# A fused attention and expert block: the first head's low half moved off VectorE, per-group work moved between steps, four output slots

### What does this kernel compute?

```python
def xattn(q, k, v, mask, Wq, Wk, Wv, Wo, heads=16):      # 128 sequences of 64 rows, width 128
    qh, kh, vh = proj_heads(q, Wq), proj_heads(k, Wk), proj_heads(v, Wv)
    probs = softmax(einsum('bhqd,bhkd->bhqk', qh, kh) + mask)
    return merge_heads(einsum('bhqk,bhkd->bhqd', probs, vh)) @ Wo

def ffn(x, Wg, bg, W1, b1, W2, b2):                      # 8 experts, 2 per row
    w, idx = top_k(softmax(x @ Wg + bg), 2); w = w / sum(w)
    comb = sum(one_hot(idx, 8) * w)
    y = relu(x @ W1[e] + b1[e]) @ W2[e] + b2[e]          # for each expert e
    return sum(comb[e] * y[e])

x = x + tanh(g_xattn) * xattn(layernorm(x), ctx, ctx, mask, Wq, Wk, Wv, Wo)
x = x + tanh(g_ffn) * ffn(layernorm(x), Wg, bg, W1, b1, W2, b2)
```

### What was edited?

Of the two heads of a step, the first gets its low half another way: TensorE adds the negative of the high half into the bank with one more matmul by a minus identity, and ScalarE copies the remainder out. The second head's is left to VectorE. The transposes of a group's inputs stand in the middle of a step, behind the scores, and the context's two steps earlier. Statistics, roots, shifts and the routing's exponential stand a step (or a place in a step) away from what they read. The expert outputs in SBUF have four slots in place of two, the rows and weights of a unit share one semaphore, which is waited for before the rows are turned, and the store of a finished group stands a step later.

```diff
-NW, NR, NG = 6, 3, 4
+NW, NR, NY, NG = 6, 3, 4, 4
...
+            def queries_rest(g, h):                       # TensorE
+                pe.wait_ge(s_q_high, g * H + h + 1)
...
+                pe.matmul(bk("Q", g, h)[:, :].rearrange("p (b q) -> p b q", b=GB), minus_ident[:, :],
+                          qH[:, g % 2, 2 * j + g2, :, h2, :], start=False, stop=True,
+                          skip_group_check=True).then_inc(s_q_rest, 1)
...
             def turn_slots(n):
-                pe.wait_ge(*unit_rows_in(n))
+                pe.wait_ge(*unit_loaded(n))
...
             def hidden(n):
-                pe.wait_ge(*unit_weights_in(n))
...
                 if within(s, B):
                     scores(s)
+                if i == 4 and within(g + 1, GROUPS):
+                    transposes("ctxT", g + 1, ctx_raw[:, (g + 1) % 2], ctx_loaded(g + 1), s_ctxT)
+                if i == 6 and within(g + 2, GROUPS):
+                    transposes("xT", g + 2, xhat, (s_ln[0]["rows"], g + 3), s_xT)
+                if i == 7 and within(g - 1, GROUPS):
+                    transposes("x2T", g - 1, x2hat[:, (g - 1) % 2], (s_ln[1]["rows"], g), s_x2T)
+                if within(g + 1, GROUPS):
+                    queries_rest(g + 1, 2 * i)
                 if within(s - 2, B):
                     transpose_probs(s - 2)
...
                     expert_out(unit_at(s - 2))
-                if i == 6 and within(g + 2, GROUPS):
-                    transposes("xT", ...)
-                if i == 6 - sooner and within(g + 1, GROUPS):
-                    transposes("ctxT", ...)
-                if i == 7 and within(g - 1, GROUPS):
-                    transposes("x2T", ...)
...
+            def queries_rest_low(g, h):                   # ScalarE
+                act.wait_ge(s_q_rest, g * H // 2 + h // 2 + 1)
+                act.activation(qL[:, g % 2, 2 * j + g2, :, h2, :], bk("Q", g, h)[:, :]...,
+                               ACT.Copy).then_inc(s_q_low[0], 1)
...
             def expert_rows(n):
-                if n >= 2:
-                    act.wait_ge(*unit_stored(n - 2))
-                act.activation(y_rows[:, n % 2]...
+                if n >= NY:
+                    act.wait_ge(*unit_stored(n - NY))
+                act.activation(y_rows[:, n % NY]...
...
                     mask_into_bank(s + 1)
+                if i == 1 and within(g - 2, GROUPS):
+                    act.wait_ge(s_gshift, g - 1)
+                    act.activation(expo[:, :, :], expo[:, :, :], ACT.Exp).then_inc(s_gate_exp, 1)
                 if within(g + 1, GROUPS):
                     queries_high(g + 1, 2 * i + 1)
+                    queries_rest_low(g + 1, 2 * i)
...
-                if i == 6 - sooner and within(g + 1, GROUPS):
+                if i == 4 and within(g + 1, GROUPS):
                     ...transposed_high("ctxT", ...)
...
-                if i == 5 and within(g - 1, GROUPS):
+                if i == 6 and within(g - 1, GROUPS):
                     ln_rows(1, ...)
-                if i == 0 and within(g - 2, GROUPS):
-                    act.wait_ge(s_gshift, g - 1)
-                    act.activation(expo[:, :, :], expo[:, :, :], ACT.Exp).then_inc(s_gate_exp, 1)
...
-                if within(g + 1, GROUPS):                 # VectorE, first thing of its step's softmax work
-                    queries_low(g + 1, 2 * i)
...
-                    if i == 3 - sooner:
+                    if i == 2 - sooner:
                         ln_stats(0, g + 2, ...)
-                    if i == 4 - sooner:
                         ln_aggr(0, g + 2)
                         ln_var(0, g + 2)
-                    if i == 5 - sooner:
+                    if i == 4 - sooner:
                         ln_shift(0, g + 2)
...
+                if within(g + 2, GROUPS) and i == 3 - sooner:    # GpSimd, now first in its step
+                    reciprocal_root(0, g + 2)
+                if within(g - 1, GROUPS) and i == 5:
+                    reciprocal_root(1, g - 1)
...
-                if combine_at(s - 3) is not None and combine_at(s - 3) % GT == GT - 1:
-                    store(combine_at(s - 3) // GT)
+                if combine_at(s - 4) is not None and combine_at(s - 4) % GT == GT - 1:
+                    store(combine_at(s - 4) // GT)
```

More of the change, by code:

```diff
@@ L73 @@
 COMBINE_STEP = combine_steps()
-FIRST, LAST = -GB, COMBINE_STEP[-1] + 4
+FIRST, LAST = -GB, COMBINE_STEP[-1] + 5
 def within(i, n):
@@ L109, in flamingo_block @@
         before16 = sb("before16", [P, P], F16)
+        minus_ident = sb("minus_ident", [P, P], F16)
         tri = sb("tri", [P, E, E])
@@ L186, in flamingo_block @@
         rest = rows_at + NR * 2 * D
-        arena = sb("arena", [P, max(rest + 2 * 2 * D + NG * 2 * D, E * 3 * HID)])
+        arena = sb("arena", [P, max(rest + (NY + NG) * 2 * D, E * 3 * HID)])
         ring = arena[:, 0:NW * WPACK]
@@ L191, in flamingo_block @@
         slot_rows = arena[:, rows_at:rest].rearrange("p (r t f) -> p r t f", r=NR, t=2)
-        y_rows = arena[:, rest:rest + 4 * D].rearrange("p (b t d) -> p b t d", b=2, t=2)
-        got = arena[:, rest + 4 * D:rest + 4 * D + NG * 2 * D].rearrange("p (r k d) -> p r k d", r=NG, k=2)
+        y_rows = arena[:, rest:rest + NY * 2 * D].rearrange("p (b t d) -> p b t d", b=NY, t=2)
+        got = arena[:, rest + NY * 2 * D:rest + (NY + NG) * 2 * D].rearrange("p (r k d) -> p r k d", r=NG, k=2)
         halves16 = arena[:, 0:E * 2 * HID].bitcast(F16).rearrange("p (e f) -> p e f", e=E)
@@ L226, in flamingo_block @@
         s_x2_back = [sem(f"x2_back{i}") for i in range(2)]
-        s_rows_in = [sem(f"slot_rows_in{i}") for i in range(NR)]
-        s_w_in = [sem(f"expert_in{i}") for i in range(NW)]
-        s_y_stored = [sem(f"y_stored{i}") for i in range(2)]
+        s_unit_in = [sem(f"slot_rows_and_expert_in{i}") for i in range(NW)]
+        s_y_stored = [sem(f"y_stored{i}") for i in range(NY)]
         s_store = [sem(f"stored{i}") for i in range(2)]
@@ L234, in flamingo_block @@
         s_wpe, s_xT, s_ctxT, s_x2T = sem("weights_pe"), sem("xT"), sem("ctxT"), sem("x2T")
+        s_q_rest, s_minus = sem("q_rest"), sem("minus_ident")
         s_q, s_v, s_scores, s_pt, s_pv, s_wo = (sem(n) for n in ("q", "v", "scores", "pt", "pv", "wo"))
@@ L287, in scattered, with unit_loaded @@
             return s_scatter[g % 2], 16 * 2 * GT * (g // 2 + 1)
[L289 to L293, removed]
+        def unit_loaded(n):
+            return s_unit_in[n % NW], 32 * (n // NW + 1)
         def unit_stored(n):
-            return s_y_stored[n % 2], 16 * (n // 2 + 1)
+            return s_y_stored[n % NY], 16 * (n // NY + 1)
         score_bank, turn = bank[:NSCORE], bank[NSCORE:]
@@ L350, in queries @@
                              (xtH[:, g % 2, :], xtL[:, g % 2, :])).then_inc(s_q, 1)
+            def queries_rest(g, h):
+                pe.wait_ge(s_q_high, g * H + h + 1)
+                if g == 0 and h == 0:
+                    pe.wait_ge(s_minus, 2)
+                j, h2, g2 = h // 4, h % 4 // 2, h % 2
+                pe.matmul(bk("Q", g, h)[:, :].rearrange("p (b q) -> p b q", b=GB), minus_ident[:, :],
+                          qH[:, g % 2, 2 * j + g2, :, h2, :], start=False, stop=True,
+                          skip_group_check=True).then_inc(s_q_rest, 1)
             def values(t, g2):
@@ L511, in _ @@
                 g, i = s // GB, s % GB
-                sooner = 2 if s < 0 else 0
                 if within(g + 1, GROUPS):
@@ L536, in _ @@
                     expert_out(unit_at(s - 2))
-                if i == 6 and within(g + 2, GROUPS):
-                    transposes("xT", g + 2, xhat, (s_ln[0]["rows"], g + 3), s_xT)
-                if i == 6 - sooner and within(g + 1, GROUPS):
-                    transposes("ctxT", g + 1, ctx_raw[:, (g + 1) % 2], ctx_loaded(g + 1), s_ctxT)
-                if i == 7 and within(g - 1, GROUPS):
-                    transposes("x2T", g - 1, x2hat[:, (g - 1) % 2], (s_ln[1]["rows"], g), s_x2T)
         @block.scalar
@@ L556, in queries_high @@
                                ACT.Copy).then_inc(s_q_high, 1)
+            def queries_rest_low(g, h):
+                act.wait_ge(s_q_rest, g * H // 2 + h // 2 + 1)
+                j, h2, g2 = h // 4, h % 4 // 2, h % 2
+                act.activation(qL[:, g % 2, 2 * j + g2, :, h2, :], bk("Q", g, h)[:, :].rearrange("p (b q) -> p b q", b=GB),
+                               ACT.Copy).then_inc(s_q_low[0], 1)
             def transposed_high(name, g, high, after, freed, count):
@@ L598, in expert_rows @@
                 act.wait_ge(s_y, n + 1)
-                if n >= 2:
-                    act.wait_ge(*unit_stored(n - 2))
-                act.activation(y_rows[:, n % 2].rearrange("p t d -> p (t d)"), bk("y", n)[:, 0:2 * D], ACT.Copy,
+                if n >= NY:
+                    act.wait_ge(*unit_stored(n - NY))
+                act.activation(y_rows[:, n % NY].rearrange("p t d -> p (t d)"), bk("y", n)[:, 0:2 * D], ACT.Copy,
```

(24 more changed lines are left out.)

### What does the profiler show before the change?

How to read it: one execution, slowest core, us unless ns; L and a number is a source line. 1 busy time by engine, 2 the same in 40 slices (tenths; PEclk the granted TensorE clock), 3 DMA queues, 4 the chain that set the end, 5 groups by cost and what they waited for, 6 DMA issues and landing times.

```text
span 1157.8 us, 33893 instructions
## 1 busy us (share of the span) xinstructions
PE 894.8 (77%) x12236; PEld 692.8 (60%) x12236; DVE 866.0 (75%) x2033; ACT 735.5 (64%) x1529; POOL 694.7 (60%) x795
## 2 busy tenths in 40 slices
PE   5799888888878797888998877798898777666620
PEld 4466556566556675666776656676676666455520
DVE  3899889898989797989898968889897856432210
ACT  3887877777686776776877666677776653333310
POOL 3144364656555354453548887844458888588786
PEclk9999999999999999999999989999999988788875
DMA  7368655656466765444555556544556665677841
GB/s 172 101 185 250 170 149 156 170 142 182 124 186 187 195 179 127 108 127 107 136 129 136 140 134 155 143 115 98 134 133 162 164 177 154 176 213 223 235 132 41
DMA packets 248646, 177.94 MB, mean 154 GB/s; under 512 B 37009, under 2 KB 230049, under 8 KB 248481
## 3 DMA queue, kind: packets, MB, share of 16 engines
q1 hardware_dynamic: 240288, 158.98, 51.9%
q0 software_dynamic: 8192, 16.79, 5.5%
HBM read 78.04 MB, written 64.09 MB: 123 GB/s over the span
## 4 chain that ended last, share of the span: by engine, by line
POOL 22%; DVE 18%; PE 12%; issue 10%; ACT 6%; DMA 2%; SPq 1%; DVEq 0%; POOLq 0%; ACTq 0%
POOL arena L1028 8%; PE bank L90 3%; PE bank L92 3%; PE bank L91 3%; POOL arena L1038 3%; POOL slots L1015 3%; DVE row_max L936 2%; DVE otL L954 2%; POOL x_back L1041 2%; POOL x_back L1043 2%; POOL ptL L1080 2%; DVE hidL L909 2%; POOL prob L1086 1%; DMA slots<-arena 1%; DVE qL L736 1%
## 5 line engine op out<-in xcount | busy, mean ns | idle before, releaser
L1080 POOL TENSOR_TENSOR ptL<-pt,ptH 128x512 f16<-128x512 f32 x128 | 148.6, 1161 | 286.5 <-ACT pt L660 285.8
L736 DVE TENSOR_TENSOR qL<-bank,qH 128x512 f16<-128x512 f32 x256 | 174.3, 684 | 52.3 <-ACT qH L555 50.1
L555 ACT ACTIVATE qH<-bank 128x512 f16<-128x512 f32 x256 | 153.2, 600 | 49.5 <-PE bank L92 47.9
L1086 POOL TENSOR_TENSOR prob<-prob,row_inv 128x512 f32<-128x512 f32 x128 | 134.7, 1053 | 39.2 <-DVE row_inv L942 39.0
L1015 POOL DMA_INDIRECT slots<-x2hat,slot x128 | 128.2, 1001 | 38.7 <-issue 30.4
L1028 POOL DMA_INDIRECT arena<-slots,slot x128 | 124.1, 969 | 37.2 <-issue 25.9
L90 PE MATMUL bank<-xtH,aH 128*128 128x512 f16 x256 | 99.8, 390 | 33.5 <-DVE hidL L909 21.8
L90 PE MATMUL bank<-ptH,vdH 128*128 128x64 f16 x1024 | 116.9, 199 | 6.2 <-DVE x L897 3.2
L384 PE MATMUL bank<-ident,prob 128*128 128x128 f32 x512 | 83.7, 287 | 45.7 <-POOL prob L1086 28.7
L91 PE MATMUL bank<-ptL,vdH 128*128 128x64 f16 x1024 | 117.2, 200 | 0.0
L92 PE MATMUL bank<-ptH,vdL 128*128 128x64 f16 x1024 | 117.1, 199 | 0.0
(11 more groups left out here) (165 smaller groups left out, 3363.2 us busy)
## 6 DMA issues: line engine op xcount, KB each, us to landing
arena<-expert_weights SPq DMA_DIRECT2D x99, 352.0 KB
slots<-zeros SPq DMA_DIRECT2D x60, 512.0 KB, 3.4
vdH<-vH SPq DMA_DIRECT2D x256, 64.0 KB
vdL<-vL SPq DMA_DIRECT2D x256, 64.0 KB
arena<-slots SPq DMA_DIRECT2D x99, 128.0 KB
slots<-arena SPq DMA_DIRECT2D x99, 128.0 KB
x_raw<-in_x SPq DMA_DIRECT2D x16, 256.0 KB, 4.5
ctx_raw<-in_ctx SPq DMA_DIRECT2D x16, 256.0 KB, 4.6
```

The costliest lines, as they stand in the source:

```text
L555: act.activation(qH[:, g % 2, 2 * j + g2, :, h2, :], bk("Q", g, h)[:, :].rearrange("p (b q) -> p b q", b=GB), ACT.Copy).then_inc(s_q_high, 1)
L736: dve.tensor_tensor(qL[at], bk("Q", g, h)[:, :].rearrange("p (b q) -> p b q", b=GB), qH[at], ALU.subtract).then_inc(s_q_low[h % 2], 1)
L1080: pool.tensor_tensor(ptL[:, b % 2, :], pt[:, b % 2, :], ptH[:, b % 2, :], ALU.subtract).then_inc(s_pt_low, 1)
L1086: pool.tensor_tensor(p, p, row_inv[:, b % NPB, :].unsqueeze(2).to_broadcast([P, JG, S]), ALU.mult).then_inc(s_normal, 1)
```

### How fast was the old version?

| | before |
|---|---|
| median of the timed runs | 1157.11 us |
| profiled execution, its own time | 1159.49 us |
| its span | 1157.8 us |
| TensorE matmul busy | 894.8 us (77%) |
| VectorE busy | 866.0 us (75%) |
| ScalarE busy | 735.5 us (64%) |
| GpSimd busy | 694.7 us (60%) |

### Did it help?

New time over old: 0.994, so faster.

The changed kernel takes 1150.64 us (median of 11 runs, 1148.28 to 1155.08); beside it the kernel before took 1157.54. The ratio is 0.994 (95% interval 0.9923 to 0.9956): faster by 0.6%, 7 us, where 62 us were forecast. The profiled execution has a span of 1149.4 us.

A forecast was written before the change was run, and what follows sets the result against it. VectorE's lateness was taken to set much of the attention step, with TensorE the limit after the change. Gains of 45, 8 and 9 us, 62 in all, from 1157 gave about 1095 us, between 1060 and 1140.

The forecast's parts named there:

- the new way to the first head's low half: Attention steps: 684 ns less VectorE work per step makes each of 128 steps 0.35 us shorter, 45 us in all.
- the moved per-group work: Work done once per group: sheds waits, such as ScalarE's 46.0 us for the routing's shift, mostly slack; 8 us counted.
- the output slots: End of the kernel: four slots remove ScalarE's 72.1 us wait, but loads and GpSimd then set the pace; 9 us counted.
- VectorE's busy time as what sets the step: Attention steps: VectorE falls from about 6.1 to 5.4 us per step, TensorE becomes the limit, step 6.75 us.
- VectorE's lateness: Attention steps: TensorE's weight loads wait 52.7 us for banks VectorE frees late; sets much of the 7.1 us step.
- The way to the other side: Attention steps: ScalarE's remainder copy delays its others, TensorE waits 0.3 us more per step, 1180 us; slower given 0.11.

### Why was the prediction wrong?

**What the measured 0.6% is made of.** The forecast was 62 us less: 45 from the new way to the first head's low half (one of the two subtractions of each step taken from VectorE, and a matmul on TensorE and a copy on ScalarE in its place), 8 from the moved per-group work, 9 from the output slots. The main cause of the miss is the first. With the rest of the change and without the new way the kernel takes 1141.64 us, 15 less than the 1156.70 of the kernel before; with the new way it takes 1150.64, so that it costs 9 us where 45 were to be gained. Both of these kernels contain a second loss. The moved transpose of the context made a wait on TensorE, and with the context's low half made before the layer norm's small operations on VectorE, and all else as changed, the kernel takes 1127.64 us, 23 less.

**The step that failed: VectorE's busy time as what sets the step.** The prediction took 88 us from VectorE, found TensorE next in load, supposed that it would then be busy 93% of the time, and counted 0.35 us less in each of 128 steps, 45 us. Made alone in the kernel before, the move made it slower, 1177.11 us against 1156.70, and in the changed kernel TensorE stayed at 85% (170.64 of 200 us). The prediction read VectorE's lateness from TensorE's waits of 52.7 us for the low half of the experts' hidden values. They did not go with VectorE's load: they were 45.3 us with the move alone, and 13.4 with the rest of the change and without the move. VectorE was the busiest engine next to TensorE, but the subtraction taken away stood ahead of the values' low half, which must wait for ScalarE's high half. Alone, the move raised that wait from 9.0 to 77.8 us; in the changed kernel it is 66.7, and with the subtraction put back 9.2. The subtraction was done in the shadow of a wait, and the busy share doesn't tell such work from work that isn't. This shows why nothing was gained; why the move costs time is another question, taken up below.

**A nearly full VectorE: the sign fits, the reason is not shown.** In the first 47 steps, which have no expert units, and once the per-group waits were gone, VectorE was busy 190.40 of 200 us; there the move gave 8.0 us. In the last 80, at 175.79 of 200, it cost 15.2. The page "Perfetto Trace Analysis" of the Trainium skill, in its section Optimizing Scalar/DVE Operations, says that moving work from VectorE to ScalarE may make sense if VectorE is saturated. The trace agrees in the sign of both stretches, but 6.5 of the 8.0 us lie in one step of the group, in which TensorE's wait for the bank of the transposed context fell from 13.3 to 7.0 us over these groups. So most of that gain is one wait in each group, and not every step made shorter.

**The way to the other side was named, but priced as unlikely.** The prediction said that ScalarE's copy would come behind TensorE's work, free banks later and make TensorE wait, and gave 1180 us for it. Such a wait can be made: with that copy three operations later on ScalarE the kernel took 1216.28 us, and the product of probabilities and values started 0.10 us after the copy had freed its bank. But it is not what the changed kernel pays: TensorE's idle time before that product is 10.7 us there, and 11.0 with both subtractions on VectorE. Nor is it the added matmul's own wait for ScalarE, 3.2 us in all. One more matmul of the same size on TensorE, with no wait, took 1144.19 us against 1141.64, so by the medians some 6.5 of the 9 us are more than TensorE's columns. What they are stays open. In the last 80 steps TensorE is busy 12.1 us longer than with both subtractions on VectorE (532.46 us against 520.33) and idle 3.1 longer, at granted clocks of 0.96 and 0.95; ScalarE's added time alone was not tried.

**The per-group work was mis-sized, 8 us for 15.** The prediction called most of ScalarE's 46.0 us of waiting for the routing's shift slack. But in the fifth step of each group (counted from zero) before, ScalarE stood for the layer norm's shift (3.85 us in one of them), and VectorE and TensorE then stood about 2 us each for ScalarE; without expert units that step took 10.90 us where its neighbours took 5. It takes 5.94 in the changed kernel. The waits of ScalarE for the layer norm's and the routing's shifts fell from 50.0 and 46.0 us to 11.3 and 9.1. The 15 us are all of the change but the new way to the low half, with the shared semaphore and the later store in it; these were not run apart. They are what is left after the next point's wait, which that kernel has too.

**A term that was missing: the bank of the transposed context.** Six banks go round, and nothing in the prediction asked who gets a bank six products later. With expert units in the step the transpose's bank came up again in TensorE's next step, and TensorE stood 2.48 us until VectorE had read it, because VectorE had a layer norm's shift, statistics and variance first. With that order swapped the wait is 0.18 us, the step 6.99 us instead of 9.54, and the kernel 23 us faster. In the 4 us behind the wait TensorE's granted clock was 0.58, and 1.00 with the order swapped; how much of the 23 us comes from the clock was not separated.

**The end: 9 us counted, none found.** The prediction counted the end of the kernel shorter, because four output slots would free ScalarE. They took its 72.1 us wait away, and with two slots in the changed kernel it is back at 61.2 us and the time the same (1151.16 against 1150.64). After the last attention step both kernels need the same, 197.2 and 196.3 us: GpSimd goes from gather to gather there (76.87 of the last 100 us busy), and a wait of ScalarE's is off its path.

### What carries over to other kernels?

Before work is taken from a busy engine, look at what it does right after: if it then waits for another engine, the work was free where it stood, and its new place may not be. When a buffer is one of a ring, count along the ring to the next taker, and put its last reader ahead of small work that nobody is waiting for; here two lines in another order gave 23 us. Read a gain by stretch and by step, for the same move gained 8 us in one stretch, most of it in one step of the group, and lost 15 in the next.

### What was not expected of the hardware?

One more 128x512 matmul on TensorE in each step, 128 in all at 381 ns each by the profile (48.8 us), moved the median by 2.6 us, which is within the runs' spread. TensorE's matmuls showed 172 of 200 us busy without it, and their busy time in the whole kernel rose from 894.1 to 904.3 us. Neither the busy share nor the sum of the added durations told what the matmul would cost.
